# One multiplication of the hidden quantisation moved from VectorE to GpSimd

**Profiler page.** One profiled execution on the slowest core, in us unless ns is written; L12 is line 12 of the kernel. 1 busy time (PEld: TensorE's weight loads), 2 busy tenths in 40 slices (PEclk: granted clock), 3 DMA queues, 4 the chain that ended last, 5 costly groups with the idle time before them and its releaser, 6 DMA issues. The chain is left out here.

```text
span 1254.3 us, 19876 instructions
## 1 busy us (share of the span) xinstructions
PE 1033.0 (82%) x6123; PEld 602.0 (48%) x6123; DVE 954.2 (76%) x2438; ACT 649.7 (52%) x1083; POOL 511.4 (41%) x745
## 2 busy tenths in 40 slices
PE   6868989997888994765699999999998656877767
PEld 4456777745667773553222222232222335664545
DVE  5449997738999764978799999999999399671650
ACT  3535455423544542232368898878888513523332
POOL 1226544205654421556444654533557146103330
PEclk9979999998999998886579999999999879888879
DMA  6654222334422201000000001000111000000001
GB/s 172 165 172 129 74 68 67 80 122 135 134 68 68 68 0 64 1 0 1 1 1 18 18 1 35 18 34 18 45 56 36 24 1 1 1 1 1 1 1 34
DMA packets 53367, 60.53 MB, mean 48 GB/s; under 512 B 2042, under 2 KB 48034, under 8 KB 53284
## 3 DMA queue, kind: packets, MB, share of 16 engines
q1 hardware_dynamic: 53284, 59.51, 15.6%
HBM read 40.56 MB, written 18.94 MB: 47 GB/s over the span
## 5 line engine op out<-in xcount | busy, mean ns | idle before, releaser
L1917 DVE TENSOR_REDUCE BIG<-PS 128x1 f32<-128x512 f32 x512 | 319.3, 683 | 28.1 <-PE PS L987 26.6
L1423 ACT ACTIVATE MID<-PS 128x1024 f32<-128x1024 f32 x193 | 192.0, 1025 | 37.3 <-PE PS L997 35.6
L2144 POOL TENSOR_TENSOR MID<-MID 128x256 f32<-128x256 f32 (+1 forms) x128 | 101.5, 796 | 243.0 <-ACT MID L1308 219.3
L987 PE MATMUL PS<-MID 64*128 64x512 bf16 x512 | 165.4, 404 | 7.7 <-DVE BIG L1917 3.3
L771 PE MATMUL PS<-BIG,XNT 128*128 (+4 forms) x384 | 152.9, 510 | 2.5 <-DVE BIG L1781 1.4
L800 PEld LDWEIGHTS PS<-BIG,MID 128*128 128x128 f32 x1152 | 142.9, 197 | 14.6 <-issue 8.1
L800 PE MATMUL PS<-BIG,MID 128*128 (+1 forms) x1152 | 145.8, 282 | 0.2 <-ACT MID L1322 0.2
L1305 ACT ACTIVATE MID<-BIG,GT 128x128 f32 (+13 forms) x112 | 81.1, 724 | 122.8 <-DVE MID L1712 122.2
L997 PE MATMUL PS<-MID 64*128 64x512 bf16 x512 | 126.1, 388 | 2.8 <-ACT MID L1423 2.1
L790 PE MATMUL PS<-CST,MID 128*128 128x128 f32 x576 | 90.1, 285 | 44.9 <-DVE MID L1744 43.8
L1322 ACT COPY MID<-PS 128x512 f32<-128x512 f32 (+3 forms) x192 | 84.5, 474 | 71.7 <-PE PS L790 71.2
(11 more groups left out here) (303 smaller groups left out, 1898.1 us busy)
## 6 DMA issues: line engine op xcount, KB each, us to landing
skew<-MID SPq DMA_DIRECT2D x16, 1024.0 KB, 4.7
MID<-skew SPq DMA_DIRECT2D x16, 1024.0 KB, 5.4
BIG<-sums SPq DMA_DIRECT2D x2, 3584.0 KB, 27.4
MT<-in_L_ffn_up_weights SPq DMA_DIRECT2D x5, 512.0 KB, 3.8
NW<-in_L_ffn_down_weights SPq DMA_DIRECT2D x5, 512.0 KB, 3.6
NW<-in_L_ffn_up_weights SPq DMA_DIRECT2D x4, 512.0 KB, 3.7
MT<-in_L_ffn_down_weights SPq DMA_DIRECT2D x4, 512.0 KB, 3.6
skew<-CST SPq DMA_DIRECT2D x2, 512.0 KB, 4.5
```

Of the source, the lines that this page charges most:

```text
L987: mm(d_bank(D_AT[e]), Q1T[u % 2][rows, h // 2, P * i:P * i + P], KT[u % 2][rows, h // 2, BANK * c:BANK * c + BANK], start=True, stop=True) ...
L1423: nc.scalar.activation(PSLOT[n % NP], slot, ACT.Exp).then_inc(a_left, 1)
L1917: nc.vector.reduce_max(MX[:, u % 2, i, h, c:c + 1], d_bank(n), AX.X).then_inc(d_left, 1)
L2144: ptt(E[:, k, c:c + w], E[:, k, c:c + w], WN[:, T % 2, bass.ds(h, 1), 256 - w:256].rearrange("p o s -> p (o s)"), ALU.mult).then_inc(ew_re ...
```

**Timings so far.**

| what | value |
|---|---|
| median of 3 runs | 1253.46 us (1251.68 to 1254.77) |
| profiled execution: its time, its span | 1256.23 us, 1254.3 us |
| DVE, ACT, POOL busy in the whole span | 954.2 us, 649.7 us, 511.4 us |
| first feed-forward layer: first product L1855, last residual L1832 | 490.87 us, 561.74 us |
| second layer: first product L1855 | 999.26 us |
| stretch 505 to 552 us: DVE, PE, POOL, ACT busy | 45.04, 34.34, 25.08, 14.70 us |
| one pair's steps after the product: L1632, L1634, L1635, L1636, L1643 | 0.89, 0.20, 0.20, 0.43, 0.89 us |
| and L1644, L1645, L1646 | 0.53, 0.53, 0.89 us |
| residual L1832; statistics L1582 (x4) and L1585 (x4) | 0.41 us; 0.87 and 0.38 us |
| inverse deviation on GpSimd, L2105 to L2108, from 529.63 to 532.07 us | 2.44 us |

**Computes.**

```python
def fp4_quant_dequant(x):                       # blocks of 16 along the last dimension
    xb = x.reshape(shape[:-1] + (shape[-1] // BLOCK, BLOCK))
    scale = jnp.max(jnp.abs(xb), axis=-1, keepdims=True) / 6.0
    scale = jnp.maximum(scale, jnp.float32(1e-12))
    xn = xb / scale
    idx = jnp.searchsorted(_MID, jnp.abs(xn))
    q = _GRID[idx] * jnp.sign(xn) * scale
    return q.reshape(shape)

def fp4_linear(x, w):
    return jnp.einsum('bsk,nk->bsn', fp4_quant_dequant(x), fp4_quant_dequant(w))

gate = fp4_linear(x, w_gate)
y = fp4_linear(x, w_up)
h = jax.nn.silu(gate) * y
return fp4_linear(h, w_down)
...
x = x + _L0_ffn_ref(_layernorm(x, axis=-1), ...)
```

**Patch.** For the hidden jobs the multiplication by the block reciprocals is issued by GpSimd. DVE signals `q_scale` after the reciprocal and waits for `q_scaled` before the next step. The residual of an earlier pair, with its statistics, is issued between scales and rounding instead of after the rounding. The jobs "x" and "w" keep the multiplication on DVE.

```diff
@@ vector engine
-                link(nc.vector.reciprocal(rc, rc))
+                last = nc.vector.reciprocal(rc, rc)
+                if kind == "h":
+                    last.then_inc(q_scale, 1)
+                else:
+                    link(last)
 
             def quantise_round(f, kind, k):
...
-                link(tt(q_blocks(v), q_blocks(src), rc.unsqueeze(2).broadcast_to([P, nb, FBLK]), ALU.mult))
+                if kind == "h":
+                    dve.wait_ge(q_scaled, f * (NT // 2) + k + 1)
+                else:
+                    link(tt(q_blocks(v), q_blocks(src), rc.unsqueeze(2).broadcast_to([P, nb, FBLK]), ALU.mult))
...
-                    quantise(f, kind, k)
+                    quantise_scales(f, kind, k)
                     if kind == "h" and k >= 2:
                         add_residual(pending.pop(0))
+                    quantise_round(f, kind, k)
@@ GpSimd
-                v, m, sc, _ = q_work(f, kind, k)
+                v, m, sc, rc = q_work(f, kind, k)
+                if kind == "h":
+                    src = q_shape(f, kind, k)[0]
+                    pool.wait_ge(q_scale, f * (NT // 2) + k + 1)
+                    ptt(v.rearrange("p (n c) -> p n c", c=FBLK), src.rearrange("p (n c) -> p n c", c=FBLK),
+                        rc.unsqueeze(2).broadcast_to([P, nb, FBLK]), ALU.mult).then_inc(q_scaled, 1)
                 pool.wait_ge(q_round, q + 1)
                 ptt(v, v, m, ALU.subtract).then_inc(q_diff, 1)
```

More of the change, by code:

```diff
@@ L268, in build @@
         ffw_ready = sem("ffw_ready")
+        q_scale = sem("q_scale")
+        q_scaled = sem("q_scaled")
         q_round = sem("q_round")
```

**Forecast.** DVE sets the pace in a feed-forward layer (busy 45.04 of 47 us), GpSimd is the second link. Longer waits in the pairs sum to +8.1 us a layer, about +16 for two (or +14): 1268 us, range 1261 to 1275.

**Effect.** Run time went up by 1.4%.

The changed kernel takes 1270.1 us (median of 4 runs, 1269.9 to 1272.26), against 1253.72 us before (4 runs). The ratio is 1.0137, with a 95% interval of 1.0119 to 1.0154: slower by about 16.4 us. The profiled execution spans 1270.3 us, 16.0 more than the one of before.

A forecast was written before the change was run, and what follows sets the result against it.

The forecast's parts named there:

- the scale step slips in first: In each feed-forward pair, DVE's scale step is not held by GpSimd: 6.9 us a pair instead of 7.4, two layers +14.
- if the scale step were never held and the operation hidden in most pairs: Feed-forward layers: DVE loses its 0.89 us in twelve pairs or so, kernel 1246 us; chance of faster 0.04.

**Why the forecast was right.**

The forecast was 1268 us (1261 to 1275), slower; 1270.1 us were measured. It held, though by two errors that cancelled, which is luck: the layers came out 3.7 us smaller than forecast, and a loss of 3.2 us behind them was not forecast at all.

The main cause is shown. DVE cannot go on without the multiplied values, and GpSimd takes its instructions in the order written. The multiplication comes behind the subtraction and the scaling of the pair before and, in the two pairs of a layer that follow the statistics of a group (pairs 4 and 6, counted from 0), also behind the four small steps of that group's inverse deviation. These four pairs of the two layers hold 11.2 of the 12.46 us that the layers lost; what the others lose and gain nearly cancels. Pair 4 of the first layer took 8.67 us for 5.82: +1.2 because GpSimd's scaling holds up DVE's second scale step, +1.4 for the inverse deviation ahead of the multiplication, +0.5 for the longer operation with its two semaphore hops (the signals to GpSimd and back), and -0.3 because the residual now lies in the wait. Two runs show the two large parts:

- With the inverse deviation moved behind the next multiplication, and nothing else changed, these pairs fell from 8.51 to 8.67 us to 7.19 to 7.26, and the two layers from 12.46 us over before to 5.76. The kernel went from 1270.1 to 1261.6 us; of that only the 6.7 us in the layers are read as effect, since stretches that the edit does not touch differed as well.
- With the residual and the statistics put ahead of the rounding, and the multiplication left on DVE, these pairs took 7.10 us for 5.82, and the kernel 1263.5 us for 1253.6.

Step by step:

- *Forecast: DVE loses 0.89 us of work in each pair, but gets its operand 1.6 us after the reciprocal, where it needed 0.92.* Right. The first step that needs the multiplied values started 1.50 to 1.52 us after the reciprocal in every pair but 4 and 6 (0.96 before). The first three pairs of a layer lost 0.22 to 0.75 us (0.7 forecast), the last 0.77 and 1.23 (0.7).
- *Forecast: Pair 3 gains 0.9, pair 5 gains 0.8, by the hidden statistics.* Right: 0.96 to 1.10 and 0.90 us.
- *Forecast: In every pair DVE's scale step is held until GpSimd has finished the pair before; 2 us less in all if the scale step slips in first.* Right for pairs 4 to 7, where one of the two scale steps took 1.37 to 1.41 us (mostly the first slipped in with 0.20 us, and the second was caught, so nothing was gained). It is not so in every pair: in pair 0 both took 0.20 us, and in pairs 1 to 3 the hold was as long as in the kernel before. Pairs 5 and 7 had been held for about 1.2 us before already, so the new order adds 1.2 us in pairs 4 and 6 and 0.2 in these. A pair without inverse deviation took 7.26 us (7.4 forecast).
- *Forecast: Behind pairs 3 and 5 the inverse deviation comes first: 9.3 us for 5.82.* Right mechanism, mis-sized term: 8.51 to 8.67 us. I took 2.44 us for the four steps, from a stretch where DVE's operations on 704 elements ran beside them; here the last two took 0.20 and 0.24 us where they had taken 0.41 and 0.51, and the four lasted 1.96 us. That is 0.5 of the 0.6 to 0.8 us by which each of these four pairs was forecast too long.
- *Forecast: if the scale step were never held and the operation hidden in most pairs, 1246 us.* It did not come, for the scale step was held. Its sum is also short of a term: twelve times 0.89 us are 10.7, which gives 1243 us; 1246 holds only if the other four pairs lose 0.7 us each.
- *Forecast: +8.1 us a layer, +16 in all, and nothing outside, as TensorE's products stay inside DVE's periods.* This is the step that failed. The layers gave 6.05 and 6.41 us, and 3.2 us came in the stage behind the second layer (from the last residual to the aggregate of the next group's statistics, 35.46 us for 32.26), at a granted clock of 0.50 (1.2 GHz) where the kernel before had 1.00 (2.4 GHz). Four matmuls there took 1.12 us for 0.65. The products do fit into DVE's waits inside the layer, but the clock at which the next stage starts was part of the outcome. Behind the first layer no such loss came (0.10 us to the second).
- Why the clock is low there stays open. Ahead of it TensorE had idled 5.45 us and then 2.68 us in the second layer, but with extra matmuls in both places the clock stood at 1.00 to the layer's end and fell right behind it, and the stage still took 34.78 us. The same kind of matmuls put into the kernel before brought the low clock to that stage too (34.78 us for 32.26), while both its layers kept their length. With the new order alone, and with the multiplication on GpSimd alone, the stage kept its 32.2 us, although the clock had been down to 0.50 inside the layer there too: it was back at 1.00 when the stage began. These are single profiled executions. All four of the changed kernel had a lower mean clock (0.899 to 0.906) than the kernel before had in 13 (0.909 to 0.915), but in which stage it was low in those without a profile is not known.

The Trainium skill, SBUF — State Buffer, section "Who interferes with whom", says that a DVE instruction with two inputs in SBUF and a GpSimd instruction that reads SBUF exclude one another for the whole instruction, and that with at most one such input, outside the two-port modes, DVE is left alone. The rows agree where GpSimd's operation is large: the held step has 44 elements a partition and both inputs in SBUF, takes 0.20 us alone and took 1.41 us, to the end of GpSimd's 1.39 us; the gated product, one of whose inputs is in PSUM, took 0.88 us beside GpSimd's subtraction, and 0.89 with GpSimd idle. They do not bear out "for the whole instruction" where it is small. In the kernel before, DVE's multiplication (L1643, two inputs in SBUF) started at 530.52 and took its usual 0.89 us, though this step of GpSimd, which reads SBUF, ran until 530.98:

```profile
529.94 1.04 POOL L2106 TENSOR_TENSOR rs_y<-var_eps,minus_half 128x4 f32<-128x4 f32 x1
```

**What to carry to other kernels.**

Before moving an operation to a less busy engine, write down that engine's instructions in their order between the event that starts the new operation and the one that needs it: busy shares (41% for GpSimd before the change) do not tell that it is occupied just then. Independent small work of that engine belongs behind the operation that another engine waits for, not ahead of it. Work that seems only to delay a critical engine may be what separates two instructions that exclude each other, so reorder it alone first and time that.

**What the runs showed of the hardware that was not expected.**

- A tiny step pays the whole of a large one: the second scale step (128x44) took 1.41 us instead of 0.20, having started 0.04 us after a GpSimd operation of 1.39 us. The step before it, started while GpSimd passed from one operation to the next, took 0.20.
- It goes the other way too: GpSimd's first two inverse-deviation steps took 0.56 and 1.29 us where DVE's 128x704 steps of 0.53 us ran beside them (with the inverse deviation moved behind the multiplication), and 0.23 and 1.04 us where DVE had only its reciprocal and the residual beside them (in the changed kernel).
- Nine extra matmuls in an idle place of the kernel before, which left the layer's length unchanged, came, in the profiled execution, with a low clock in the next stage (2.5 us more) and, over 10 runs, with times from 1252.26 to 1259.28 us, where the kernel before spread over 1252.91 to 1255.32 in 13.
